# Self-attention scores as 32-row products in four row groups, with two masked query copies

### What does this kernel compute?

```python
q = _rope(x @ wq.T); k = _rope(x @ wk.T); v = _rope(x @ wv.T)
qh = (q @ wqi.T + bqi).reshape(b, m, h, hd)      # h = 16, hd = 16
kh = (k @ wki.T + bki).reshape(b, m, h, hd)
vh = (v @ wvi.T + bvi).reshape(b, m, h, hd)
scores = jnp.einsum('bqhd,bkhd->bhqk', qh, kh) / jnp.sqrt(jnp.float32(hd))
scores = jnp.where(causal, scores, jnp.float32(-jnp.inf))
attn = jax.nn.softmax(scores, axis=-1)
o = jnp.einsum('bhqk,bkhd->bqhd', attn, vh).reshape(b, m, d)
return o @ out_w.T + out_b
```

### Which lines change?

Rows of the query and key projections are permuted on the host, so that each group of 32 partitions holds two heads of each half. The product of one head then takes the 32 rows of its group, and a copy of the queries in which one of the two heads is zeroed. There are two copies of each half instead of eight; VectorE writes them straight out of PSUM with bias, scale and mask in one operation each, in place of `qT`. All 16 products come in one sequence on TensorE, after the four masks, and go to the four row groups and four banks in turn. On VectorE, the maximum and subtraction of banks 2 and 3 are moved ahead of the rotation products.

```diff
-    qT = st.sb("qT", [P, KC, ROWS])
-    qm = st.sb("qm", [P, KC, HPC, ROWS])
+    qm = st.sb("qm", [P, KC, 2, ROWS])
...
+            pool.tensor_scalar(hms[:, :], hm[:, :], HD ** -0.5, None, ALU.mult).then_inc(s["hms"], 1)
...
-                    need(pool, s["q_sb"], i + 2)
-                    need(pool, scores[3], i + 1)
-                    for c in range(KC):
-                        done = pool.tensor_tensor(qm[:, c, :, :], qT[:, c, :].unsqueeze(1).to_broadcast([P, HPC, ROWS]),
-                                                  hm[:, :].unsqueeze(2).to_broadcast([P, HPC, ROWS]), ALU.mult)
-                        done.then_inc(s["qm"], 1)
...
-            def bank_scores(j, i):
-
-                if j % 2 == 0:
-                    need(pe, s["qm"], 2 * i + 1 + j // 2)
+            def all_scores(i):
+
+                need(pe, s["q_sb"], i + 1)
                 need(pe, s["k_sb"], i + 1)
-                need(pe, pt_sb[j], i)
-                pe.matmul(ps_s[0:ROWS, j, 0:4 * ROWS], identb[0:ROWS, 0:ROWS], causalb[:, :, :], start=True, stop=False)
+                for j in range(4):
+                    need(pe, pt_sb[j], i)
+                    pe.matmul(ps_s[0:ROWS, j, 0:4 * ROWS], identb[0:ROWS, 0:ROWS], causalb[:, :, :], start=True, stop=False)
                 for g in range(4):
-                    h = 4 * j + g
-                    done = pe.matmul(ps_s[0:ROWS, j, g * ROWS:(g + 1) * ROWS], qm[:, h // HPC, h % HPC, :],
-                                     kT[:, h // HPC, :], start=False, stop=g == 3)
-                done.then_inc(scores[j], 1)
+                    for j in range(4):
+                        done = pe.matmul(ps_s[0:ROWS, j, g * ROWS:(g + 1) * ROWS], qm[32 * j:32 * j + 32, g // 2, g % 2, :],
+                                         kT[32 * j:32 * j + 32, g // 2, :], start=False, stop=g == 3)
+                        if g == 3:
+                            done.then_inc(scores[j], 1)
...
                 if main:
-                    bank_scores(0, i)
-                    bank_scores(1, i)
+                    all_scores(i)
...
-                if main:
-                    bank_scores(2, i)
...
                 if main:
-                    bank_scores(3, i)
                     bank_transposes(0, i)
...
+                if main:
+                    shift((2, 3), i)
                 if pre:
 
                     need(dve, s["prj1"], i + 2)
...
                     done.then_inc(s["rope_mul"], 1)
-                if main:
-                    shift((2, 3), i)
...
                     need(dve, s["qk_ps"], i + 2)
-                    need(dve, s["qm"], 2 * i + 2)
+                    need(dve, scores[3], i + 1)
                     for c in range(KC):
-                        done = dve.tensor_scalar(qT[:, c, :], ps_p[:, 0, c * ROWS:(c + 1) * ROWS], bqk[:, 0, c:c + 1], HD ** -0.5, ALU.add, ALU.mult)
+                        for r in range(2):
+                            done = dve.tensor_scalar(qm[:, c, r, :], ps_p[:, 0, c * ROWS:(c + 1) * ROWS], bqk[:, 0, c:c + 1], hms[:, r:r + 1], ALU.add, ALU.mult)
                     done.then_inc(s["q_sb"], 1)
...
+    fours = np.arange(D).reshape(4, KC, 2, HD).transpose(1, 0, 2, 3).reshape(-1)
+    outs = fours, fours, np.arange(D)
```

More of the change, by code:

```diff
@@ L204, in self_attention @@
     cs = st.sb("cs", [P, 2, ROWS])
-    hm = st.sb("hm", [P, HPC])
+    hm = st.sb("hm", [P, 2])
+    hms = st.sb("hms", [P, 2])
     pc = st.sb("pc", [P, 3, 2, ROWS])
@@ L236, in self_attention @@
         "first_in", "w_in", "const", "zeros", "xT_ps", "xT_sb", "prj1", "rope_mul", "rope", "qk_ps", "v_ps", "q_sb",
-        "k_sb", "v_sb", "qm", "xb", "o_ps", "oT_sb", "otr_ps", "rden", "o_sb", "oT2_ps", "oT2_sb", "y_ps", "y_sb",
+        "k_sb", "v_sb", "hms", "xb", "o_ps", "oT_sb", "otr_ps", "rden", "o_sb", "oT2_ps", "oT2_sb", "y_ps", "y_sb",
         "stat", "mv", "ve", "rstd", "xo")}
@@ L527, in body @@
                         dve.wait_ge(s["w_in"], 112)
+                        dve.wait_ge(s["hms"], 1)
                     need(dve, s["qk_ps"], i + 2)
-                    need(dve, s["qm"], 2 * i + 2)
+                    need(dve, scores[3], i + 1)
                     for c in range(KC):
-                        done = dve.tensor_scalar(qT[:, c, :], ps_p[:, 0, c * ROWS:(c + 1) * ROWS], bqk[:, 0, c:c + 1], HD ** -0.5, ALU.add, ALU.mult)
+                        for r in range(2):
+                            done = dve.tensor_scalar(qm[:, c, r, :], ps_p[:, 0, c * ROWS:(c + 1) * ROWS], bqk[:, 0, c:c + 1], hms[:, r:r + 1], ALU.add, ALU.mult)
                     done.then_inc(s["q_sb"], 1)
@@ L2284, in layout @@
         "sa_w1": np.stack([chunked(a[f"L0_attn_w{c}"][split].T) for c in "qkv"], axis=1),
-        "sa_w2": np.stack([chunked(ipw[n * D:(n + 1) * D][:, split].T) for n in range(3)], axis=1),
+        "sa_w2": np.stack([chunked(ipw[n * D:(n + 1) * D][outs[n]][:, split].T) for n in range(3)], axis=1),
         "sa_wo": chunked(a["L0_attn_out_w"].T),
-        "sa_bqk": np.stack([columns(ipb[0:D]), columns(ipb[D:2 * D])], axis=1),
+        "sa_bqk": np.stack([columns(ipb[n * D:(n + 1) * D][fours]) for n in range(2)], axis=1),
         "sa_bv": every(ipb[2 * D:]),
@@ L2292, in layout @@
         "rope": np.stack([np.cos(angle), np.sin(angle)], axis=1).astype(f32),
-        "head_mask": (np.arange(P)[:, None] // HD == np.arange(HPC)[None, :]).astype(f32),
+        "head_mask": (np.arange(P)[:, None] // HD % 2 == np.arange(2)[None, :]).astype(f32),
     }
```

### Where does the old version spend its time?

The page is one execution under the profiler, slowest core; times in us unless marked ns, Lnnn a source line. Parts: engine busy times, 40 slices in busy tenths (PEclk is TensorE's granted clock), DMA queues, the critical chain, the costliest instruction groups (busy, mean ns, idle before and its releaser), DMA issues. The chain is left out here.

```text
span 1690.3 us, 37864 instructions
## 1 busy us (share of the span) xinstructions
PE 1343.7 (79%) x11474; PEld 1149.1 (68%) x11475; DVE 997.2 (59%) x3183; ACT 612.7 (36%) x1398; POOL 853.7 (51%) x874
## 2 busy tenths in 40 slices
PE   7989984799999727999999789579989994079930
PEld 6878883688888626878788578469878893056620
DVE  3656553577788545333343378467888883365536
ACT  2333331354454421222222279334544442134310
POOL 3443334667777325576860065566776753122246
PEclk9999995899999858999999989689999997589975
DMA  5566666766665263222200042376666641712223
GB/s 153 105 129 132 121 128 153 184 175 180 181 178 149 49 238 141 102 99 99 99 28 28 23 121 66 87 200 177 183 186 161 168 119 46 300 52 79 79 78 106
DMA packets 147618, 214.73 MB, mean 127 GB/s; under 512 B 36304, under 2 KB 134178, under 8 KB 145698
## 3 DMA queue, kind: packets, MB, share of 16 engines
q1 hardware_dynamic: 129078, 142.42, 31.3%
q10 hardware_dynamic: 9216, 35.60, 8.4%
q0 software_dynamic: 9200, 35.17, 6.0%
HBM read 130.71 MB, written 82.38 MB: 126 GB/s over the span
## 5 line engine op out<-in xcount | busy, mean ns | idle before, releaser
L1027 ACT ACTIVATE xa_pT<-xa_ps_t 121x400 f32<-121x400 f32 (+1 forms) x384 | 180.7, 504 | 194.8 <-PE xa_ps_t L870 188.2
L870 PE MATMUL xa_ps_t<-xa_qs,xa_ks 112*121 112x200 f32 (+1 forms) x768 | 157.7, 311 | 13.0 <-POOL xa_qs L772 10.9
L851 PE MATMUL xa_ps_s<-xa_ks,xa_qs 96*100 96x362 f32 x512 | 137.8, 352 | 22.9 <-DMA xa_qs<-qd 14.2
L772 POOL TENSOR_TENSOR xa_qs<-xa_nzT,xa_w_pick 16x800 fp32r<-16x800 f32 x64 | 98.2, 1534 | 100.7 <-ACT xa_nzT L1015 60.9
L870 PEld LDWEIGHTS xa_ps_t<-xa_qs,xa_ks 112*121 112x121 f32 (+1 forms) x768 | 129.3, 190 | 25.2 <-issue 8.1
L1093 DVE CUSTOM_DVE_ANT_0 xa_junk<-xa_ps_s,xa_mb 100x361 bf16<-100x361 f32 x256 | 125.4, 529 | 25.1 <-issue 25.0
L1085 DVE TENSOR_REDUCE xa_nmx<-xa_ps_s 100x2 f32<-100x722 f32 x128 | 115.0, 905 | 37.8 <-PE xa_ps_s L851 36.7
L1429 POOL TENSOR_TENSOR w_split<-w_raw,w_zero 128x6144 fp32r<-128x6144 f32 x7 | 73.0, 10423 | 94.0 <-DVEq L1681 85.5
L1658 DVE TENSOR_TENSOR ff_h<-ff_ps_u,ff_rg 128x512 f32<-128x512 f32 x64 | 44.3, 692 | 121.3 <-PE ff_ps_u L1576 77.8
L1606 PE MATMUL ff_ps_y<-w_split,ff_hT_hi 128*128 x256 | 99.1, 420 | 15.0 <-DVE ff_hT_lo L1662 13.2
L2043 POOL TENSOR_TENSOR ff_rstd<-ff_ve,ff_minus_half 128x1 f32<-128x1 f32 x40 | 30.3, 759 | 146.2 <-DVE ff_ve L2145 146.2
(11 more groups left out here) (310 smaller groups left out, 3949.5 us busy)
## 6 DMA issues: line engine op xcount, KB each, us to landing
xa_ks<-kd ACTq DMA_DIRECT2D x192, 181.0 KB, 4.0
xs<-sa_zeros SPq DMA_DIRECT2D x16, 1664.0 KB, 10.7
kd<-xa_kp SPq DMA_DIRECT2D x64, 362.0 KB, 3.5
w_raw<-in_ff_w POOLq DMA_DIRECT2D x7, 3072.0 KB, 10.8
xa_ctx<-in_ctxT SPq DMA_DIRECT2D x32, 361.0 KB, 4.2
xa_qs<-qd SPq DMA_DIRECT2D x192, 50.0 KB, 2.2
ff_x<-xs SPq DMA_DIRECT2D x72, 128.0 KB, 2.0
xs<-ff_y SPq DMA_DIRECT2D x72, 128.0 KB, 1.7
```

The lines of the kernel that those rows point to most:

```text
L772: pool.tensor_tensor(qs[k][rows, h, :, :, :].rearrange("p r g n -> p (r g) n"), nzT[h][rows, :].unsqueeze(1).to_broadcast([ONES, 8, ROWS]) ...
L851: done = pe.matmul(ps_s[0:ROWS, 2 * (p % 2) + r, 0:KEYS_EVEN], qs[at.slot(1)][0:PACK, p // 4, r, p % 4, :], ks[k][0:PACK, p, :], start=Tru ...
L870: done = pe.matmul(ps_t[0:kn, u % 2, g * 2 * ROWS:(g + 1) * 2 * ROWS], ks[k][0:PACK + ONES, 2 * t + g, k0:k0 + kn], qs[at.slot(0)][0:PACK ...
L1027: act.activation(pT[at.slot(0, 2)][0:kn, 4 * t:4 * t + 4, c, :], ps_t[0:kn, u % 2, 0:QUAD].rearrange("p (h n) -> p h n", h=4), ACT.Exp).th ...
```

### How fast was the old version?

| | us |
|---|---|
| median of 3 runs | 1685.17 (1683.85 to 1689.04) |
| the profiled execution's own time | 1692.39 |
| its span | 1690.3 |
| TensorE busy, of the span | 1343.7 (79%) |
| VectorE busy | 997.2 (59%) |
| GpSimd busy | 853.7 (51%) |
| TensorE busy in 84 to 148 us (self-attention) | 58.86 of 64 |
| VectorE busy in the same stretch | 38.61 of 64 |
| GpSimd busy in the same stretch | 24.85 of 64 |

### What was predicted before the run?

A loop through VectorE, GpSimd and TensorE bounds the step: 13.15 + 2.1 + 0.5 - 0.85 = 14.9 us, with 1.5 for the clock 16.3 against 15.25; 15 steps +16 us, less 3 at the start: 1697 us, range 1671 to 1717.

### Faster or slower?

Change in run time: +1.8%.

| | before | after |
|---|---|---|
| median, us | 1687.11 (4 runs, 1683.85 to 1689.52) | 1719.51 (4 runs, 1717.33 to 1727.72) |
| profiled execution, its span | 1690.3 | 1715.5 |
| last store of the self-attention stage issued at | 262.13 | 295.73 |

The ratio is 1.0185, 95% interval 1.0146 to 1.0224: slower by 32 us. The medians, not the single profiled executions, give this figure. The last store comes 33.6 us later in the trace of after, so the loss lies in the changed stage. In these two traces the rest of the program gives back 8.4 us (1715.5 - 295.73 against 1690.3 - 262.13), 2.2 of them between this store and the next stage's first conversion. The cause of the other 6.2 is not shown.

A forecast was written before the change was run, and what follows sets the result against it.

The forecast's parts named there:

- The step is a loop and not TensorE's load: Self-attention step: an undisturbed step of 13.15 us is set by a loop through VectorE, GpSimd and TensorE, not TensorE's load.
- Four query operations instead of two: 0.5 us: VectorE, ahead of k: the queries become four operations instead of two, adding about 0.5 us to the loop.
- Four 32-row products run side by side; scores ready 1.6 us after the start: TensorE scores: 0.9 us for 32 records plus four masks of about 0.17, so all banks are ready at 1.6 us.
- the other way out that was named: TensorE scores: if the row groups do not overlap, step 17.4 us and kernel about 1715 us; no separate chance given.
- The order adds 2.1 us, the earlier scores give back 0.85; together with the queries the step would be 14.9: VectorE loop: 13.15 + 2.1 for subtraction moved ahead + 0.5 for queries - 0.85 for earlier first reduce = 14.9 us.
- The waits for x vanish: x load: the fill is issued 1 us in, x comes 11.2 us later, before it is needed at 14.
- TensorE's idle time of 2.5 us lowers the clock, at 1.5 us a step: TensorE before w2: 2.6 us lighter, it idles about 2.5 us, the clock falls, 1.5 us a step, giving 16.3.
- 16.3 against 15.25 makes 16 us: Self-attention stage: step of 16.3 us against an average 15.25 before; 15 steps make +16 us.
- Less 3 us at the start: Start of the program: some 3 us taken off the 16 us that the 15 steps add.
- The way to the other side that was named: TensorE before w2: clock holds through the idle time, step 14.9 us, kernel about 1678 us; faster overall was given 0.36.

### Why the prediction held in its mechanism and missed in its size

The main cause of the 32 us: on VectorE the maximum and subtraction of two banks now stand ahead of the rotation products, in the loop that sets the step. The loop is the chain from one step's scores through reduce and subtract, the rotation, the products with the second weights (w2), queries, keys and p times v to the next step's scores, each waiting for the one before. TensorE, which has less to do, stays idle for 2.8 us ahead of w2. It then runs w2 and what follows at half clock, and this too is in the loop. With only VectorE's order put back, and the 32-row products and two query copies kept, the kernel took 1677.2 us: 42 us less than the change (1719.5) and less than before (1687 to 1689).

The account of a step, each line from a run:

| | us a step |
|---|---|
| before, with the x load moved ahead of the zero fill, mean of 15 | 13.14 |
| the change with VectorE's order put back, one step at full clock (mean of 15: 14.31) | 13.71 |
| the change, TensorE's idle time filled with spare products, one step (mean of 15: 14.94) | 14.98 |
| the change, mean of 15 | 17.01 |
| before, as it was, with its waits for x, mean of 15 | 14.80 |

So the four query operations on VectorE ahead of k, and the rest of the change, cost 0.57 us; the order costs 1.27; the clock 2.03. The waits for x that went away are worth 14.80 - 13.14 = 1.66. 0.57 + 1.27 + 2.03 - 1.66 = 2.21 us, and 15 steps make 33 us. Two of the lines are single steps, and neighbouring steps differ by up to 0.15 us, so the parts are good to about 0.1 us. Their sum is exact, as it is 17.01 - 14.80.

The table also shows that the 32-row products shortened no step: with VectorE's order put back, an undisturbed step is 13.71 us against 13.14. That kernel is faster than before because its waits for x are nearly gone. No run has the 32-row products together with the x load ahead of the fill.

Point by point:

- *The step is a loop and not TensorE's load.* Right. The change relieved TensorE and made the step longer.
- *Four query operations instead of two: 0.5 us.* Nearly right. They take 1.25 us instead of 0.55, and where the clock is full TensorE then waits 0.49 us for k ahead of the x transposes; this is most of the 0.57 us above.
- *Four 32-row products run side by side; scores ready 1.6 us after the start.* Nearly right. 32 score records take 0.96 us, against 0.87 for eight before, and the last ends 1.8 us after the masks began; VectorE's first reduce starts then too. So the other way out that was named, row groups that do not overlap, a step of 17.4 us and a kernel of 1715, did not happen, though its time is near the measured one. The Trainium skill, "TensorE: Matmul & The Clock Gate", section "Measured speedup vs the span model", has 3.07 times for four row tiles of 512 columns; with 100 columns the rows here make it 4 x 0.87 / 0.96 = 3.6 times.
- *The order adds 2.1 us, the earlier scores give back 0.85; together with the queries the step would be 14.9.* The sum was right: 14.98 us with the clock held. Its terms are not separate savings and costs. With the order put back, w2 starts 8.50 us after the masks, against 8.55 before: the earlier scores give back almost nothing there, since VectorE waits 0.61 us for the first projections ahead of the rotation products. They give something back only where the subtraction stands in between, and the order, net of that, costs 1.27.
- *The waits for x vanish.* Right for the change: the fill starts 0.6 us after the masks instead of 3.2, and every x tile is there in time. With the shorter step of VectorE's order put back, five small waits for x remain, 3.1 us together.
- *TensorE's idle time of 2.5 us lowers the clock, at 1.5 us a step.* The mechanism was right, and this is the first step that failed, in its size. The idle time is 2.8 us and the clock costs 2.0 us. The 1.5 had been taken from a step of before in which the low clock met scores and masks. Here it met w2 (3.74 instead of 2.03), on which q, k and everything after them hang, the transposes of a bank behind it (0.87 instead of 0.51), and the products for the values (1.8 instead of 1.03). The sum also has a small slip: 14.9 + 1.5 is 16.4, and 16.3 was used.
- *16.3 against 15.25 makes 16 us.* This is the second size that failed. The mean step of before was put at 15.25 us, half of an alternating pair in mid-stage. The trace has only six waits after the start in 15 steps, since the first steps need none, so the mean was 14.80. The difference of a step is 2.2 us, not 1.05.
- *Less 3 us at the start.* This did not come, and is the third. GpSimd's copies had been done by halves, and TensorE could begin on the first half; now it waits for all four query operations and for k. From the start of w2 to the first masks it is 6.13 us (16.86 to 22.99) against 6.03 before (16.24 to 22.27). The other 0.6 us of the later start is not the change's: with nothing altered but SyncE's order, the kernel before also reached its first masks at 22.97, as its first projections took 5.37 us instead of 4.80 (5.44 in the change).
- The forecast was 1697 us, 12 above the median of 1685 that was known, in a range up to 1717; measured were 32 more than before. The three misses have one sign and add up to some 21 us: 17.01 - 16.3 = 0.71, of which 0.5 is the clock, times 15, is 11 us; 15.25 - 14.80, times 15, is 7 us; the start is nearly 4 us.

The way to the other side that was named, that the clock holds through the idle time and the kernel ends at 1678 us, can be read off the run with spare products: with the clock held it took 1690.8 us and not 1678, that is no change from before. It was too hopeful mostly by the same two sizes, the mean of before and the start.

### What carries over to other kernels?

Before an operation is moved ahead on an engine, follow the loop of the step through it: here 2.1 us of maximum and subtraction were moved from beside the loop into it. The saving on TensorE (0.96 us of scores instead of four times 0.87) lay outside the loop and could not make up for it. When work is taken from TensorE and the loop does not shorten, it turns into idle time, and the idle time can cost more than the operation itself by the clock (here 2.03 us against 1.27); look at the granted clock in the stretch behind the longest wait. Where steps alternate, take the mean from the first to the last step and not from a pair, and see whether a small load stands in the queue behind a large fill: putting it ahead took 1.2% off the kernel before with no other change.

### What did the runs show of the hardware?

Which idle times were followed by a low clock here: 2.65 to 2.82 us in every step of the changed kernel but the first (3.8 us) went with a granted clock of 0.53 from 150 to 155 us, and w2 ran low from its first product on. In the kernel before, 2.45 us ahead of the x transposes at 154.02 us and 2.0 us near the end of the stage (249.49) were followed by low stretches that began 1.1 to 1.2 us after the work had started again.

The length of the idle time does not settle it. With VectorE's order put back, TensorE was idle for 1.44 or 1.52 us ahead of w2 in every step from the second on. From the third step on w2 mostly took 2.03 us, but twice the clock was low after 1.52 us of idle time: at 190.04 w2 took 3.50 us, and at 106.63 it took 2.13 us with the transposes behind it at 0.87 instead of 0.51. Why these two steps and not the others is not shown.

The Trainium skill, "TensorE: Matmul & The Clock Gate", section "What's actually happening", has the gate with just two rates, 1.2 and 2.4 GHz. The trace agrees: w2 takes 3.74 or 2.03 us, with few values between. Of these, 2.13 us is followed by transposes at the lower rate (0.87), and 3.50 and 3.54 are followed by the products for the values at the higher (1.03), so there the clock changed while w2 ran.

The clock fell nearly alike in each of the changed kernel's steps, and eleven spare products of about 0.24 us each held it; they made the kernel 29 us faster though nothing reads what they write.
